# A vision block's front reordered, its raw feed-forward weights moved apart, and their rounding set behind the head mixing

## What was changed

- `x_in`, `b_kv`, `ew_t`, the mask, `th` and `yt` now lie in one tile `staged`, which later takes the raw feed-forward weights; these no longer lie in `an`. `up_t`, `down_t` and `w_out` are therefore sent only after the token mixer's projection.
- `b_kv` and `rows` are spread over the partitions in memory beforehand, not by the transfer. `b_kv` goes second, and the mixing inputs, `rows` and the constants ahead of the large weights.
- VectorE takes the class token's statistics after the products and its normalised column after `y`; the class value's products come after the second normalisation. TensorE takes all class values after the projection, and the class output during the mixing.
- ScalarE sums all three raw weights; the sums' total and the scales are taken during the mixing. GpSimd's six passes follow the mixing's 16 groups, ahead of the feed-forward's roots; VectorE clips two weights ahead of the class row's and first tile's residual and the third behind their quantisation.

```diff
...
-        x_in = sb("x_in", [P, IN_W])
+        staged = sb("staged", [P, 3 * FI * M // P])
+        early, _ = columns([("rest", 3 * FI * M // P - EARLY_W), ("x_in", IN_W), ("b_kv", 2 * P), ("ew_t", TT * T),
+                            ("mask", TT * T // 4), ("th", MC * T), ("yt", MC * T)])
+        x_in = staged[:, early["x_in"]]
         xt = x_in[:, IN_X:IN_KV].rearrange("p (c l) -> p c l", c=MC)
         w_kv_tok, w_q_tok, half_bq = x_in[:, IN_KV:IN_Q], x_in[:, IN_Q:IN_BQ], x_in[:, IN_BQ:IN_W]
-        b_kv = sb("b_kv", [P, 2 * P])
-        ew_t = sb("ew_t", [P, TT, T])
-        mask_words = sb("mask_words", [P, TT * T // 4], U32)
-        mask = mask_words[:, :].bitcast(U8).rearrange("p (c l) -> p c l", c=TT)
+        b_kv = staged[:, early["b_kv"]]
+        ew_t = staged[:, early["ew_t"]].rearrange("p (c l) -> p c l", c=TT)
+        mask_words = staged[:, early["mask"]].bitcast(U32)
+        mask = staged[:, early["mask"]].bitcast(U8).rearrange("p (c l) -> p c l", c=TT)
...
-        th = sb("th", [P, MC, T])
-        yt = sb("yt", [P, MC, T])
+        th, yt = (staged[:, early[k]].rearrange("p (c l) -> p c l", c=MC) for k in ("th", "yt"))
...
-        raw = [an[:, i * FI * M // P:(i + 1) * FI * M // P] for i in range(3)]
+        raw = [staged[:, i * FI * M // P:(i + 1) * FI * M // P] for i in range(3)]
...
-        z_ps = big[0][0:H + 1, 512:512 + M]
-        total_ps = projected[TOTAL_AT % 2][:, 392:392 + 3]
+        z_ps = bank7[0:H + 1, 0:M]
+        total_ps = bank6[:, 384:384 + 3]
...
             sp.dma_start(x_in[:], t["x_in"]).then_inc(s_in, 16)
+            sp.dma_start(b_kv[:], t["b_kv"]).then_inc(s_bkv, 16)
             sp.dma_start(ew_t[:], t["w_bias_t"]).then_inc(s_bias, 16)
             sp.dma_start(mask_words[:], t["mask_t"]).then_inc(s_bias, 16)
-            sp.dma_start(b_kv[:], t["b_kv"].partition_broadcast(P)).then_inc(s_bkv, 16)
-            sp.dma_start(rows[:], t["rows"].partition_broadcast(P)).then_inc(s_rows, 16)
             sp.dma_start(mix_in[:], t["mix_in"]).then_inc(s_mix, 16)
-            sp.dma_start(w_v[:], t["w_v"]).then_inc(s_wv, 16)
-            sp.dma_start(w_out[:], t["w_out"]).then_inc(s_wout, 16)
-            for half_ in range(2):
-
-                pairs_ = slice(half_ * (INNER // 2), (half_ + 1) * (INNER // 2))
-                for i, name in ((0, "gate_t"),) if half_ == 0 else ((1, "up_t"), (2, "down_t")):
-                    sp.dma_start(raw[i], t[name]).then_inc(s_ffn[i], 16)
-                sp.dma_start(w_qk[:, :, :, pairs_], t["w_qk"][:, :, :, pairs_]).then_inc(s_wqk[half_], 16)
+            sp.dma_start(rows[:], t["rows"]).then_inc(s_rows, 16)
             sp.dma_start(const[:], t["const"]).then_inc(s_const, 16)
             sp.dma_start(mix16[:], t["mix16"]).then_inc(s_const, 16)
             sp.dma_start(ident_bf[:], t["ident_bf"]).then_inc(s_const, 16)
+            sp.dma_start(w_v[:], t["w_v"]).then_inc(s_wv, 16)
+
+            def load_qk(half_):
+                pairs_ = slice(half_ * (INNER // 2), (half_ + 1) * (INNER // 2))
+                sp.dma_start(w_qk[:, :, :, pairs_], t["w_qk"][:, :, :, pairs_]).then_inc(s_wqk[half_], 16)
+
+            load_qk(0)
+            sp.dma_start(raw[0], t["gate_t"]).then_inc(s_ffn[0], 16)
+            load_qk(1)
+
+            sp.wait_ge(*pe_mixer.at(("h", TT - 1)))
+            sp.dma_start(raw[1], t["up_t"]).then_inc(s_ffn[1], 16)
+            sp.dma_start(raw[2], t["down_t"]).then_inc(s_ffn[2], 16)
+            sp.dma_start(w_out[:], t["w_out"]).then_inc(s_wout, 16)
...
-            class_value(pairs[:VC_FIRST])
+
             pe.wait_ge(s_mix, 16)
...
-            class_value(pairs[VC_FIRST:])
-            pe.wait_ge(s_wout, 16)
-            pe.wait_ge(s_rows, 16)
-            pe.wait_ge(*dve_cls.at("vbt"))
-            def class_part(pairs_):
-
-                for p in pairs_:
-                    mm(z_ps, vbt[:, p, :], w_out[:, p, :], start=(p == 0), stop=False)
+
+            pe.wait_ge(s_wv, 16)
+            pe.wait_ge(*dve_setup.at("xc"))
+            for p in pairs:
+                for c in range(MC):
+                    last = mm(vc_ps[:, p:p + 1], w_v[:, c, p * P:(p + 1) * P], xnt[:, c, T:TK],
+                              start=(c == 0), stop=(c == MC - 1))
+            last.then_inc(*pe_cls.one("v"))
...
-            class_part(pairs[:Z_FIRST])
             for tt in tiles:
                 turn_tokens(tt)
-            class_part(pairs[Z_FIRST:])
-            mm(z_ps, last_row, b_out_row, start=False, stop=True).then_inc(*pe_cls.one("z"))
...
-                    if p == TOTAL_AT + 2:
-                        pe.wait_ge(*dve_quant.at("mean"))
...
-                if p == TOTAL_AT:
-
-                    pe.wait_ge(*act_quant.at(("abs", 2)))
-                    pe.wait_ge(*dve_quant.at(("abs", 1)))
-                    mm(total_ps, ones[:], w_sum[:], start=True, stop=True).then_inc(*pe_quant.one("total"))
...
+                pe.wait_ge(*act_quant.at(("abs", 2)))
+                mm(total_ps, ones[:], w_sum[:], start=True, stop=True).then_inc(*pe_quant.one("total"))
...
+            def class_outputs():
+
+                pe.wait_ge(s_wout, 16)
+                pe.wait_ge(s_rows, 16)
+                pe.wait_ge(*dve_cls.at("vbt"))
+                pe.wait_ge(*act_v.at((1, 1)))
+                for p in pairs:
+                    mm(z_ps, vbt[:, p, :], w_out[:, p, :], start=(p == 0), stop=False)
+                mm(z_ps, last_row, b_out_row, start=False, stop=True).then_inc(*pe_cls.one("z"))
...
+                elif n == CLASS_Z:
+                    class_outputs()
...
+                if it == 0 and g == 1:
+                    pe.wait_ge(*act_cls.at("z"))
...
-                    pe.wait_ge(*dve_quant.at(("w", 2)))
+                    pe.wait_ge(*dve_quant.at(("w", 1)))
...
             def down(i):
+                pe.wait_ge(*dve_quant.at(("w", 2)))
...
-            act.wait_ge(*pe_cls.at("z"))
-            A(z_cls[:], z_ps, ACT.Copy).then_inc(*act_cls.one("z"))
...
+            absolute(1)
             q(0)
...
-                if p == 0:
-                    absolute(2)
...
+            absolute(2)
             values(0, 0)
...
+                elif n == CLASS_Z + 1:
+                    act.wait_ge(*pe_cls.at("z"))
+                    A(z_cls[:], z_ps, ACT.Copy).then_inc(*act_cls.one("z"))
...
+            for st in tiles:
+                dve.wait_ge(*act_mixer.at(("ek", st)))
+                V.tensor_tensor(kv[:, st, :, 1, :], kv[:, st, :, 1, :], kv[:, st, :, 0, :], ALU.mult)\
+                    .then_inc(*dve_mixer.one(("ekv", st)))
+
+
+            dve.wait_ge(*pe_mixer.at(("den", 0)))
+            V.reciprocal(yt[:, 0, :], den_ps[0]).then_inc(*dve_mixer.one("rd"))
             dve.wait_ge(s_rows, 16)
             V.bn_stats(st_a[:, TT, :], cls_row).then_inc(*dve_setup.one("cst"))
...
-            for st in tiles:
-                dve.wait_ge(*act_mixer.at(("ek", st)))
-                V.tensor_tensor(kv[:, st, :, 1, :], kv[:, st, :, 1, :], kv[:, st, :, 0, :], ALU.mult)\
-                    .then_inc(*dve_mixer.one(("ekv", st)))
-
-            dve.wait_ge(s_mix, 16)
-            dve.wait_ge(*pool_mixer.at("crs"))
-            V.tensor_scalar(xnt[:, :, T], cls_t, mv_a[:, TT, 0:1], rs_a[:, TT:TT + 1], ALU.subtract, ALU.mult)\
-                .then_inc(*dve_setup.one("xc"))
-
-
-            dve.wait_ge(*pe_mixer.at(("den", 0)))
-            V.reciprocal(yt[:, 0, :], den_ps[0]).then_inc(*dve_mixer.one("rd"))
...
-            class_value()
             bias(0)
...
+            class_value()
...
-            dve.wait_ge(s_ffn[1], 16)
-            V.tensor_reduce(w_sum[:, 1:2], raw[1], AX, ALU.add, apply_absolute_value=True).then_inc(*dve_quant.one(("abs", 1)))
...
-                if p == TOTAL_AT:
-                    ffn_scales()
...
-            clip_weights(0)
...
-            clip_weights(1)
-            clip_weights(2)
...
                 dve.wait_ge(*pool_mix.at("cw"))
+                ffn_scales()
...
+            clip_weights(0)
+            clip_weights(1)
             project_class()
             project(0)
             ffn_x([row, first])
+            clip_weights(2)
             project(1)
...
-            pool.wait_ge(*dve_setup.at("cve"))
-            G.tensor_tensor(rs_a[:, TT:TT + 1], ve_a[:, TT:TT + 1], neg_half[:, 0:1], ALU.pow)\
-                .then_inc(*pool_mixer.one("crs"))
+            pool.wait_ge(*act_mixer.at("tanh"))
...
-            steps = [(i, step) for i in range(3) for step in range(2)]
             for p in pairs:
                 class_key(p)
-                if TOTAL_AT < p < HP - 1:
-                    quantise(*steps.pop(0))
...
-            for i, step in steps:
-                quantise(i, step)
...
+            for i in range(3):
+                for step in range(2):
+                    quantise(i, step)
...
-        "b_kv": np.concatenate([np.tile(x["L0_tok_Wk_b"], 2), np.tile(x["L0_tok_Wv_b"], 2)]),
```

(38 more changed lines are left out.)

## The program it belongs to

```python
# tokens: x is (8, 64, 256, 4); q, k, v are projections of it, flattened to (n, 256, 256)
ew, ek = exp(w_bias * local_mask), exp(k)
num = einsum('ts,nsd->ntd', ew, ek * v)
den = einsum('ts,nsd->ntd', ew, ek)
h = sigmoid(q) * num / den @ out_w + out_b + flatten(x)
h = layernorm(h) * ln_g + ln_b
h = concatenate([cls_tok, h], axis=1)                       # (8, 257, 256)

# attention on layernorm(h): 16 heads of 64
attn = softmax(q @ k^T * 64 ** -0.5)
attn = einsum('bhij,hg->bgij', attn, reattn_w)
attn = (attn - mean over heads) * rsqrt(var over heads + 1e-3) * gamma + beta
h = h + (attn @ v) @ w_out + b_out

# feed-forward on layernorm(h): gate, up (1024, 256) and down (256, 1024)
def weight_quant(w):
    scale = 1.0 / clip(mean(abs(w)), 1e-5)
    return clip(round(w * scale), -1, 1) / scale
def act_quant(x):
    scale = 127.0 / clip(max(abs(x), axis=-1), 1e-5)
    return clip(round(x * scale), -128, 127) / scale
h = h + bitlinear(silu(bitlinear(x, w_gate)) * bitlinear(x, w_up), w_down)
```

## The kernel as it stood

| | |
|---|---|
| time, median of 2 runs | 142.71 us (142.42 to 143.0) |
| the profiled execution's own time | 142.52 us |
| its span, slowest core | 140.7 us (all cores: 134.6 to 140.7) |
| granted TensorE clock, that core and the others | 0.915; 0.902 to 0.950 |
| busy: PE, DVE, ACT, POOL | 117.1, 96.9, 67.3, 42.4 us |

### One profiled run, no edit

How to read it: one execution, slowest core, us unless ns; L and a number is a source line. 1 busy time by engine, 2 the same in 40 slices (tenths; PEclk the granted TensorE clock), 3 DMA queues, 4 the chain that set the end, 5 groups by cost and what they waited for, 6 DMA issues and landing times.

```text
span 140.7 us, 2212 instructions; the slowest of 8 cores (134.6 to 140.7 us)
## 1 busy us (share of the span) xinstructions
PE 117.1 (83%) x731; PEld 86.9 (62%) x731; DVE 96.9 (69%) x262; ACT 67.3 (48%) x202; POOL 42.4 (30%) x105
## 2 busy tenths in 40 slices
PE   7917879989999958856998099999799899998782
PEld 7805558923888846745542097796689788853351
DVE  1221592582548999999999933696799718589962
ACT  3106200312277663477560414899867927135650
POOL 0000440330000335525376002378766502010330
PEclk9997586558999999999999956999999999999999
DMA  4699999999500134334345500000000000000011
GB/s 143 145 125 222 304 328 335 289 343 314 193 22 0 14 137 112 87 111 141 93 134 161 177 32 5 0 2 0 2 0 7 0 0 5 0 0 0 0 38 41
DMA packets 5709, 14.30 MB, mean 102 GB/s; under 512 B 577, under 2 KB 1730, under 8 KB 5058
## 3 DMA queue, kind: packets, MB, share of 16 engines
q1 hardware_dynamic: 5698, 14.16, 34.4%
HBM read 9.70 MB, written 0.26 MB: 71 GB/s over the span
## 4 chain that ended last, share of the span: by engine, by line
PE 40%; DVE 29%; DMA 14%; ACT 4%; issue 4%; POOL 3%; SPq 2%; POOLq 1%
DMA w_v<-in_w_v 12%; PE big L577 8%; DVE pst L1124 8%; DVE mx L1137 6%; DVE dck L1143 4%; PE big L455 4%; PE big L477 4%; PE small L646 3%; DMA pg<-pst 3%; PE small L618 3%; PE big L504 3%; PE big L664 3%; PE big L618 2%; DVE nb L1140 2%; PE big L529 2%
## 5 line engine op out<-in xcount | busy, mean ns | idle before, releaser
L577 PE MATMUL big<-w_mix,pg 128*128 128x128 f32 x128 | 18.3, 304 | 4.4 <-DMA pg<-pst 4.3
L577 PEld LDWEIGHTS big<-w_mix,pg 128*128 128x128 f32 x128 | 17.1, 215 | 7.3 <-issue 7.0
L838 ACT ACTIVATE pst<-big,nb 128x256 f32<-128x256 f32 x32 | 14.6, 470 | 0.0
L1185 DVE TENSOR_REDUCE var<-sqb 128x32 f32<-128x512 f32 x16 | 10.8, 676 | 5.3 <-ACT sqb L859 5.3
L859 ACT ACTIVATE sqb<-big 128x512 f32<-128x512 f32 x16 | 9.4, 589 | 8.0 <-PE big L577 7.9
L1234 DVE TENSOR_TENSOR an<-big,rstd 128x512 f32<-128x512 f32 x16 | 10.9, 681 | 1.8 <-POOL rstd L1461 1.8
L1124 DVE TENSOR_SCALAR pst<-pst,rr 128x256 f32<-128x256 f32 x28 | 11.9, 481 | 0.3
L1137 DVE TENSOR_REDUCE mx<-big 128x4 f32<-128x1024 f32 x8 | 9.7, 1214 | 1.2 <-PE big L529 1.2
L504 PE MATMUL small<-xnt,w_qk 128*128 128x257 f32 x32 | 7.9, 388 | 2.9 <-DVE nsck L1132 2.9
L529 PE MATMUL big<-qk_flat 64*128 64x256 f32 x64 | 9.1, 401 | 1.2 <-ACT pst L838 1.2
L504 PE MATMUL big<-xnt,w_qk 128*128 128x257 f32 x32 | 8.0, 391 | 1.3 <-DVE nsck L1132 1.3
(11 more groups left out here) (239 smaller groups left out, 267.7 us busy)
## 6 DMA issues: line engine op xcount, KB each, us to landing
pg<-pst SPq DMA_DIRECT2D x14, 256.0 KB
w_qk<-in_w_qk SPq DMA_DIRECT2D x2, 1024.0 KB, 25.8
w_v<-in_w_v SPq DMA_DIRECT2D x1, 1024.0 KB, 16.3
w_out<-in_w_out SPq DMA_DIRECT2D x1, 1024.0 KB, 18.0
an<-in_gate_t SPq DMA_DIRECT2D x1, 1024.0 KB, 20.2
an<-in_up_t SPq DMA_DIRECT2D x1, 1024.0 KB, 26.1
an<-in_down_t SPq DMA_DIRECT2D x1, 1024.0 KB, 27.8
mix_in<-in_mix_in SPq DMA_DIRECT2D x1, 650.0 KB, 13.5
```

The costliest lines, as they stand in the source:

```text
L577: last = mm(mix_place(n)[:, i * P:(i + 1) * P], pg[:, quarter * GB + i, j], w_mix[:], start=True, stop=True)
L838: last = A(pst_h[:, h % (2 * SLOTS), it * T:(it + 1) * T], big[p % 2][:, (j * TT + it) * T:(j * TT + it + 1) * T], ACT.Exp, bias=nb[:, h, ...
L1185: V.reduce_sum(var[:, n % DEPTH, :], sqb[:, n % DEPTH, :].rearrange("p (c g) -> p c g", g=H), AX)\
```

## On the chip

New time over old: 1.031, so slower.

| | time, median | ratio to the kernel before |
|---|---|---|
| before | 143.93 us (10 runs) | 1 |
| changed | 149.43 us (12 runs) | 1.031, 95% interval 1.019 to 1.043 |

The ratio is that of the executions in which neither die ran at a lower clock than the other (for the changed kernel 145.3 to 146.8 us); the medians are over all. The kernel is slower, where 7% less was forecast. The profiled execution took 146.44 us; its cores span 138.9 to 144.7 us.

What follows compares the result with a forecast made beforehand. Three stretches were taken to set the end: front, scores and tail. From 142.7 us, minus 9 (front), minus 8.5 (scores), plus 2.5 (mixing), plus 6 (tail), minus 0.7 (overlap) gave 133.0 us, range 128.5 to 138.0.

Steps and rivals of the forecast that it cites:

- the front: Stretch before the first query-key product: about 9 us earlier, from transfer waits removed and class-value work moved away.
- the scores: Pairs of heads up to the last store: about 8.5 us less once GpSimd's rounding moves away.
- the tail: After the mixing, six rounding passes delay the second tile's residual by 5 to 8 us, say 6.
- the mixing: Mixing groups: 2.5 us more, some 2 from the class output's matmuls and 0.5 from the scales.
- an overlap with the mixing: Tail's delay partly overlaps the 2 us the class output adds within the mixing: 0.7 us taken off.
- the way to the other side: GpSimd and VectorE block one another through all six passes: feed-forward 12 us late, front gains 5, about 144 us.
- The waits for the key-value bias (3.29 us) and the broadcast rows (2.87 us): Front, VectorE idle for these transfers: nearly all of both goes, about 6 us less one clock dip.
- may give 1 us back: Front: ScalarE's sum of the up weights, sent late, may cost 1 us of the gain.
- "5 to 6" for the pairs: Scores: moving the rounding away returns 5 to 6 us in the pairs, as TensorE then bounds them.
- The 3 us ahead of the last store: End of the scores: moving the rounding away, which stretched two short scalings to 3.84 us, returns 3 us.
- Some 2 us of the class output's 18 matmuls: Between mixing groups: some 2 us of these matmuls show, since TensorE's queue is nearly full behind them.

## Review

### Why the prediction was wrong

It said 133.0 us, a gain of 7%; measured was a loss of 3% (1.031, interval 1.019 to 1.043; 1.015 on a second occasion). Each step went in the direction forecast, and the size of each was off the same way: the front gave 6.4 us less than forecast, the scores 4.3 us less, the tail cost 2.4 us more (0.5 of it behind the second tile's residual) and the mixing 1.8 us more. The stage times below are means over the eight cores ("the mean core") unless a core is named.

**The main cause of the slower time is GpSimd's rounding between the mixing and the feed-forward.** The six passes, at 1.9 to 3.0 us each, take 14.2 us in a row from GpSimd's last mixing step on. VectorE clips two weights and then needs GpSimd's roots, which stand behind all six. The second tile's residual (its addition into `h` ahead of the feed-forward) thus comes 18.5 us behind GpSimd's last mixing step on every core, where it came 11.4 us behind it. With the passes cut to 64 of 2048 columns it was 11.4 us again and the time 4.4% under the kernel before (ratio 0.956). In their old place, between the pairs of heads, narrowing them gave 6.1 us by stages; in the tail they cost 7.2 us, and 0.5 us more behind it, since TensorE idled 5.7 us and then ran its first feed-forward products at 1.2 GHz (1.87 us where four took 1.02). So their move alone was a net loss of some 1.6 us (7.2 and 0.5 against 6.1), and the front's gain of 2.6 us did not cover that and the 4.3 us lost in the mixing. The step was forecast as 5 to 8 us, taken as 6, less 0.7 for an overlap with the mixing. There was no overlap, since the passes begin only when the mixing's last step is done, whenever that is. Each clip also holds a pass up: a narrow pass of 0.32 us took 1.39 us beside a clip of 1.23. The Trainium skill states in SBUF — State Buffer, "Who interferes with whom", that VectorE and GpSimd share a pair of ports, and that, where both need it, whichever issues first keeps it for its whole instruction. The two durations agree that the hold lasts a whole instruction; who was first they do not show, as the held pass's record starts 0.06 us ahead of the clip's. The prediction named this mutual holding as the way to the other side, with a feed-forward 12 us late, a front that gains 5 us and a time of 144 us, within 2% of the kernel before, for which it gave 5% (2% for slower). The holding was real, but small: 1.1 us on each of two passes (3.04 us instead of 1.97), where a front that gained 2.6 us and a feed-forward 7.7 us late decided.

**The front: 9 us forecast, 2.6 measured.** The waits for the key-value bias (3.29 us) and the broadcast rows (2.87 us) went as forecast, and the normalised tokens were ready at 24.3 us on the slowest core, where they had been at 32.2. What failed is the term for ScalarE's sums of the raw weights: "may give 1 us back" for the up weights, and nothing for the gate weights. The two held the front for 3.4 to 4.3 us. On the slowest core, ScalarE waited for the gate weights until 26.1 us with the turned tokens behind it, and for the up weights until 34.4 us with the first query-key eviction behind it, 2 us more each for the sum itself. The sum of the up weights had stood on VectorE, and the gate sum had cost nothing because nothing else was ready so early. With the three sums behind the last pair the first score product started at 32.0 us on the mean core instead of 36.3 (35.5 and 35.7 us in two other runs of that chip with the sums in place), the pairs took 24.3 us instead of 25.7, and the kernel was faster than the one before (ratio 0.972, 0.953 to 0.991). The other 2 us that the forecast has too much are most likely the clock's (no run held the clock up): with a sparser front TensorE was at 1.2 GHz, and with the sums moved the first two query-key products still took 3.8 and 3.2 us where they had taken 2.0 and 1.9. The Trainium skill says in PSUM — Partial Sum Buffer, "Engine vs sequencer instructions", that ScalarE's queue is strictly first in, first out; the turned tokens behind the gate sum agree.

**The scores: 8.5 us forecast, 4.2 measured.** The VectorE operations that GpSimd's passes had stretched ran at their short lengths, as forecast. The pairs gave 4.0 us on the mean core, and 5.3 us on the three cores that took 24.3 us. On the other five TensorE ran part of the first pairs at 1.2 GHz; with ScalarE's sums moved behind the last pair all eight took 24.3 us. So the "5 to 6" for the pairs was fair, and what it left out is the clock behind the front's gap. The 3 us ahead of the last store were not there: in the kernel before with its passes narrowed, the scaling was 3.2 us shorter, the store that the mixing waits for took 5.5 us to land instead of 3.0, and the mixing began only 0.5 us sooner behind the last maximum (0.2 in the changed kernel). The term was read from the duration of one instruction without the stores behind it.

**The mixing: 2.5 us forecast, 4.3 measured.** Some 2 us of the class output's 18 matmuls were to show, since TensorE was taken to be nearly a full queue ahead. It was not: while it made the class output for 4.1 us, no mixing group was waiting, and ScalarE, which squares them, idled 3.99 us. With the 18 matmuls ahead of the mixing it took 28.5 us instead of 32.9 us, of which 1.4 us came back ahead of the first group. 1.0 of those 4.4 us is the clock's: with the class output in TensorE's wait for the stored probabilities, no core began the mixing at 1.2 GHz, where five of eight had (33.4 to 33.5 us for the mixing against 31.9).

Together: 2.6, 4.0 and 0.2 us won, 4.3, 7.2 and 0.5 lost, which makes the mean core 5.1 us later (139.6 against 134.5). With the sums late, the class output early and the passes narrow at once, the kernel took 128.6 us, ratio 0.907 (0.900 to 0.914). That run rounds 64 of 2048 columns only, so it is no time for the whole work. In it the front gave 7.7 us and the pairs 5.4: most of what was forecast there can be had, and the changed kernel's three placements hid it. What the whole rounding would cost in some better place was not tried.

### What to carry to other kernels

Before an instruction is put ahead of others on an engine that works in order, ask when its input lands and what stands behind it: two sums of 2 us each that nobody needs early held the turned tokens and the first eviction, for 3.4 to 4.3 us of the mean core's front. Side work belongs where its engine idles and nobody waits for that engine next; GpSimd was idle in the tail only because the feed-forward's roots were about to be asked of it. A stretched instruction in the chain is worth no more than what the next transfer or engine lets through, so read the store behind it too. And work put where an engine would have waited can be worth more than its own time: the class output in TensorE's wait also kept the clock up.

### What the runs showed of the hardware

- Some VectorE instructions and GpSimd's passes hold one another for whole instructions, however small the held one is. A subtraction on 4 columns took 1.74 us while a rounding pass ran and 0.16 us otherwise; a pass of 64 columns took 1.39 us beside a clip and 0.32 us alone. Others are not held: the additions of a product into `h` took 0.41 and 0.40 us while a pass ran (117.9 to 120.9 us), and 0.42 us without one in the kernel before.
- A store issued 9 us sooner (69.0 against 77.7 us), behind others that were still under way, took 5.51 us to land instead of 3.00. Counted from the first of those others, the landing came 7.5 us on instead of 7.7.
- TensorE's wait for the stored probabilities (1.6 to 4.3 us idle) was followed by 1.2 GHz on some cores and not on others: a core with 2.44 us of it (sums late) lost its clock, one with 3.08 us (narrow passes) kept it. Where it was lost the mixing took 1.6 us more (33.5 against 31.9 us), 2.7 us on one core (30.8 against 28.1).
- Where TensorE kept its clock, the stages from the first mixing group to the second residual repeat to a few hundredths of a microsecond on all eight cores: 28.50 to 28.54 us for the mixing and 18.53 to 18.55 to the second residual in the run with the early class output. Cores and occasions differ in the front, by transfers and clock: the first score product started between 36.0 and 41.9 us before the change.
